# Where slot 0 of the next image pair is projected, and in which order VectorE masks scores and updates states

**Profile.** The page is one execution under the profiler, slowest core; times in us unless marked ns, Lnnn a source line. Parts: engine busy times, 40 slices in busy tenths (PEclk is TensorE's granted clock), DMA queues, the critical chain, the costliest instruction groups (busy, mean ns, idle before and its releaser), DMA issues.

```text
span 711.7 us, 21875 instructions
## 1 busy us (share of the span) xinstructions
PE 594.5 (84%) x8824; PEld 457.2 (64%) x8824; DVE 507.9 (71%) x1249; ACT 342.8 (48%) x652; POOL 359.7 (51%) x255
## 2 busy tenths in 40 slices
PE   3893489899988899899889899999888899866785
PEld 1482367757766677757767677757766677754564
DVE  1146768966787778966786768966787768957677
ACT  3742324466557533476556533476556522233343
POOL 0002735799139154899039044899039044879100
PEclk9996599999999999999999989999999989988899
DMA  5325101001151411001141411001150410000005
GB/s 181 126 86 145 59 2 61 2 2 60 61 121 61 91 32 62 2 2 66 64 112 61 91 32 61 3 2 67 59 116 2 90 32 2 2 2 1 1 2 120
DMA packets 77672, 38.13 MB, mean 54 GB/s; under 512 B 69382, under 2 KB 76166, under 8 KB 76294
## 3 DMA queue, kind: packets, MB, share of 16 engines
q1 hardware_dynamic: 77314, 36.02, 18.1%
q10 hardware_dynamic: 260, 0.72, 0.3%
HBM read 19.95 MB, written 16.78 MB: 52 GB/s over the span
## 4 chain that ended last, share of the span: by engine, by line
PE 42%; DVE 20%; POOL 16%; issue 15%; DMA 4%; ACT 2%; POOLq 1%; SPq 0%; DVEq 0%
POOL st L463 8%; PE ps L1223 6%; PE ps L1243 4%; PE pa L1170 4%; PE pa L1258 4%; POOL xn L467 4%; DVE st L749 4%; PE ps L1269 4%; PE pt L1279 3%; PE ps L1304 2%; PE ps L1213 2%; PE ps L1290 2%; PE ps L1312 2%; DVE st L756 2%; PE ps L1391 2%
## 5 line engine op out<-in xcount | busy, mean ns | idle before, releaser
L490 POOL TENSOR_TENSOR qk<-terms 128x256 f32<-128x256 f32 x64 | 47.9, 748 | 140.1 <-DVE terms L920 138.6
L463 POOL TENSOR_TENSOR st<-st,half 128x16 f32<-128x16 f32 x32 | 94.9, 2969 | 20.1 <-DVE st L758 19.8
L643 ACT ACTIVATE V<-pa 128x256 f32<-128x256 f32 x64 | 24.6, 384 | 151.5 <-DVE terms L920 151.5
L686 ACT ACTIVATE terms<-ps,b1t 128x512 f32<-128x512 f32 x128 | 80.6, 684 | 31.5 <-PE ps L1391 31.5
L458 POOL TENSOR_TENSOR xn<-X,st 128x1024 f32<-128x1024 f32 x23 | 43.8, 1903 | 79.4 <-DVE st L751 79.3
L1258 PE MATMUL pa<-wproj,xT 64*128 64x192 f32 x512 | 63.3, 367 | 24.4 <-ACT V L643 22.8
L786 DVE TENSOR_TENSOR taps<-ps,cst 126x320 f32<-126x320 f32 (+1 forms) x104 | 45.6, 480 | 51.1 <-PE ps L1223 50.8
L1424 PEld LDWEIGHTS pa<-w2t,terms 128*64 128x64 f32 x2048 | 75.7, 143 | 9.6 <-issue 1.3
L1424 PE MATMUL pa<-w2t,terms 128*64 128x64 f32 x2048 | 76.7, 228 | 0.0
L1391 PE MATMUL ps<-xT,w1t 64*128 64x256 f32 x512 | 76.0, 418 | 0.0
L1258 PEld LDWEIGHTS pa<-wproj,xT 64*128 64x128 f32 x512 | 43.9, 198 | 31.1 <-issue 26.8
(11 more groups left out here) (165 smaller groups left out, 1277.2 us busy)
## 6 DMA issues: line engine op xcount, KB each, us to landing
X<-h_scratch SPq DMA_DIRECT2D x32, 256.0 KB, 3.9
out_dram<-yraw SPq DMA_DIRECT2D x32, 256.0 KB
h_scratch<-strip SPq DMA_DIRECT2D x48, 160.0 KB, 1.8
sq<-in_x_dram SPq DMA_DIRECT2D x7, 1024.0 KB, 5.0
yraw<-in_x_dram SPq DMA_DIRECT2D x1, 1024.0 KB, 7.5
cos_t<-in_position_tables_dram SPq DMA_DIRECT2D x1, 1024.0 KB, 7.3
sin_t<-in_position_tables_dram SPq DMA_DIRECT2D x1, 1024.0 KB, 9.4
cst<-in_small_constants_dram ACTq DMA_DIRECT2D x1, 695.0 KB
```

What stands on the lines that cost most here:

```text
L463: nc.gpsimd.tensor_tensor(st[:, q, 4, :], st[:, q, 3, :], half[:, 0:2 * CQ], ALU.pow).then_inc(s_rstd, 1)
L490: nc.gpsimd.tensor_tensor(o[:, :, 0, :, :], a[:, :, 0, :, :], b[:, :, 0, :, :], ALU.subtract)
L686: nc.scalar.activation(hid[:, k % 2, h, :, :], ps[:, 2 * (k % 2):2 * (k % 2) + 2, 256 * h:256 * h + 256], ACT.Gelu_apprx_tanh, bias=b1t[:, ...
```

**Timings so far.**

| what | value |
|---|---|
| time, median of 3 runs | 712.97 us |
| profiled execution: its own time | 713.59 us |
| profiled execution: span | 711.7 us |
| TensorE matmuls busy | 594.5 us (84%) |
| VectorE busy | 507.9 us (71%) |
| ScalarE busy | 342.8 us (48%) |
| GpSimd busy | 359.7 us (51%) |
| chain that ended last | TensorE 42%, VectorE 20%, GpSimd 16%, issue 15% |

**Computes.**

```python
h = tok(x)                                      # dynamic 3x3 filter, 1024 tokens of 64 features
h = concat([cls_tok, h], axis=1)
h = h + attn(layernorm(h))
h = h + ffn(layernorm(h))

def attn(x):
    Q, K, V = rope(x @ W_Q), rope(x @ W_K, downscale=True), x @ W_V
    ret = einsum('bnd,bmd->bnm', Q, K) * D      # D: causal, 0.96875 ** distance
    return einsum('bnm,bmv->bnv', ret, V)

def ffn(x):
    weights = x @ wr + br
    idx = top_k(weights, k)                     # half of the tokens
    h = gelu(sel @ w1 + b1)
    y = (h @ w2 + b2) * w_sel
    return scatter(y) + x
```

**Patch.** Slot 0 of every pair but the first is projected into the first two banks of `ps` instead of `pa`, and TensorE does it ahead of the second layer's last step. It now waits for the gelu that last read those banks and for the first block of transposed tokens; slot 1 no longer waits for slot 0's rotation and V read. In each retention step VectorE masks the scores of slot k-2 before it updates the states of slot k-1, and the last piece of the pair before (`result`, two operations) moves from step 0 to step 1, behind the rotation of slot 1 and the states of slot 0.

```diff
-        projected = pa[:, :, :].rearrange("p u (e n) -> p (u e) n", e=2)[:, :, 0:192] \
-            .rearrange("p g (a c n) -> p g a c n", a=3, c=2)
+        def slot_view(banks):
+            return banks.rearrange("p u (e n) -> p (u e) n", e=2)[:, :, 0:192] \
+                .rearrange("p g (a c n) -> p g a c n", a=3, c=2)
...
+        def projected(j, t):
+
+            return slot_view(ps[:, 0:2, :] if t == 0 and pair(j) > 0 else pa[:, :, :])
...
                 for k in range(NSLOT + 3):
                     if 1 <= k < NSLOT:
                         rotate(j, k)
-                    if 1 <= k < NSLOT:
-                        states(j, k - 1)
                     if 0 <= k - 2 < NSLOT:
                         mask_scores(j, k - 2)
-                    if k == NSLOT:
+                    if 1 <= k <= NSLOT:
                         states(j, k - 1)
                     if 0 <= k - 3 < NSLOT:
                         add_residual(j, k - 3)
...
-                    if pair(j) > 0 and AHEAD + k < LR:
-                        result((j[0], j[1] - 1), AHEAD + k)
+                    if pair(j) > 0 and 1 <= k <= LR - AHEAD:
+                        result((j[0], j[1] - 1), AHEAD + k - 1)
...
             def project(j, t, fills=NFILL):
 
-                pe.wait_ge(s_yev, at((j[0], j[1] - 1), NQ, NQ))
-
                 pe.wait_ge(s_xte, at(j, 2 * NFILL, fills))
-
-                pe.wait_ge(s_rot, at(j, NSLOT, t))
-                pe.wait_ge(s_v, at(j, NSLOT, t))
+                if t == 0 and pair(j) > 0:
+                    pe.wait_ge(s_gelu, at((j[0], j[1] - 1), NH * NQ, NH * (NQ - 1)))
+                else:
+                    pe.wait_ge(s_yev, at((j[0], j[1] - 1), NQ, NQ))
+                if t > 1 or pair(j) == 0:
+                    pe.wait_ge(s_rot, at(j, NSLOT, t))
+                    pe.wait_ge(s_v, at(j, NSLOT, t))
...
                         last.then_inc(s_y, 1)
-                if more:
-                    project(nx, 0)
+                    if more and k == NQ - 1:
+                        project(nx, 0, fills=1)
```

More of the change, by code:

```diff
@@ L643, in read_v @@
                 nc.scalar.activation(V[:, t % VRING, :, :].rearrange("p c (g n) -> p g c n", g=4),
-                                     projected[:, :, 2, :, :], ACT.Copy).then_inc(s_v, 1)
+                                     projected(j, t)[:, :, 2, :, :], ACT.Copy).then_inc(s_v, 1)
             def read_fill(j, kind, n, bank):
@@ L914, in halves @@
                     return a.rearrange("p (u e) n -> p u e n", e=2)[:, :, e, :]
-                src = projected[:, :, 0:2, :, :].rearrange("p g a c n -> p g (a c n)")
+                src = projected(j, t)[:, :, 0:2, :, :].rearrange("p g a c n -> p g (a c n)")
                 to1, to2 = (a[:, ring, :].rearrange("p (g n) -> p g n", g=4) for a in (t1, t2))
@@ L1257, in project @@
                         us = slice(64 * u, 64 * u + 64)
-                        last = mm(projected[:, 2 * u:2 * u + 2, :, c, :], xT[us, 2 * t + c, :],
+                        last = mm(projected(j, t)[:, 2 * u:2 * u + 2, :, c, :], xT[us, 2 * t + c, :],
                                   wproj[us, :, :, :], start=True, stop=True)
```

**Forecast.** It took TensorE's order, with its waits at boundaries and in retention slots, to set the time: 6 to 8 us less at three boundaries and 10 us in the slots, about 17 us, giving 696 us, range 688 to 706.

**Outcome.** New time over old: 0.9705, so faster.

The changed kernel took 692.0 us (median, 690.27 to 693.61, 4 runs) against 713.03 us of the kernel before beside it (710.53 to 715.37): a ratio of 0.9705, 95% interval 0.9662 to 0.9749, 21.0 us less. The forecast was 696 us with a range of 688 to 706.

The account below looks back on a forecast made before the run.

Parts of the forecast that it names:

- The mask held the scores' banks: Plain retention slot: next scores' weight loads start right behind the mask; masking during VectorE's 0.84 us wait removes TensorE's 0.22 us gap.
- Its size, 10 us: Retention slots of four pairs: masking earlier gives about 3 us a pair, counted as 2.5, so 10 us in all.
- 8 plain slots at 0.17 us: Plain slots of each pair: each was to lose about 0.17 us of 3.35 us with the gap gone.
- five late slots at 0.35 us: Slots of each pair with a layer-norm sum, VectorE late: starting the sum earlier gives back about 0.35 us each.
- the one whose wait the forecast quoted, 0.87 us: A slot with a layer-norm sum: TensorE waits 0.87 us for V; about 0.35 us was to come back.
- Slot 1 starts earlier by 2.0 us at a boundary: Boundary between pairs: slot 1 follows its read directly, at about 247.3 us instead of 249.29, 2.0 us earlier.
- The push of the last network step by one projection: Boundary: projecting slot 0 first delays the last network step by at most one projection, 0.92 us.
- The moved result piece (two VectorE operations of the pair before) adds up to 0.8 us: Boundary: the moved piece stops holding up slot 1's rotation, making the gain perhaps 2.8 us instead of 2.0.
- 6 to 8: Three boundaries between pairs together: 6 to 8 us less, from 2.0, perhaps 2.8 us at each.
- the wait of 1.97 us: Boundary: TensorE idles 1.97 us until slot 0 is rotated and its V read, before slot 1 starts.
- The strongest way to slower: Network's end delayed, and VectorE without slack makes slots wait on rotation, some 0.1 us over 64 slots: about 719 us; slower, chance 0.04.

**Why the prediction was right, and where its terms were off.**

The forecast said about 17 us less, 696 us; the measured gain was 21.0 us, 692.0 us. The main cause is that TensorE waits less, in two places, and each was run without the other. Masking the scores ahead of the states, with nothing else changed, took the kernel from 713.85 to 703.4 us, as most retention slots got 0.23 or 0.52 us shorter. Projecting slot 0 into other banks ahead of the last network step (and moving the result piece), with the old order of masks and states, took it to 704.87 us, as the three boundaries between pairs got 2.5 to 3.2 us shorter, some of it through a higher clock. A boundary is here the stretch from the start of the network's last first-layer step to the start of slot 4's projection.

**The mask held the scores' banks: right.** The forecast read that the next scores' weight loads started 0.12 us behind the end of the mask, after a gap of 0.22 us on TensorE, while VectorE had idled 0.84 us ahead of the states. In the changed kernel the mask ends 0.8 us early, the gap is gone, and a plain slot (one without layer-norm work on VectorE) takes 3.12 us instead of 3.35. In both programs the scores of a slot wait for the semaphore of the mask before, though the profile puts the gap down to "issue". That the mask was the cause was shown by an added VectorE operation of 0.33 us ahead of it: in the old order the plain slots of 3.35 us grew to 3.67, in the new order none grew. The granted clock was 1.00 in slots 4 to 15 of every pair in both kernels, so the clock has no part in this.

**Its size, 10 us: near, by the luck of two errors that cancel.** The forecast counted 8 plain slots at 0.17 us and five late slots at 0.35 us per pair, cut to 2.5 us. Between slots 4 and 15 of a pair five plain slots gained 0.23 us, and two that follow a late slot were at 3.12 us already. Of four late slots, those with a layer-norm sum or variance on VectorE, three gained 0.52 us, and the one whose wait the forecast quoted, 0.87 us, gained nothing. There VectorE takes a variance and a sum in successive slots; it was busy for 3.96 of the slot's 4.06 us before, and had no idle time to give. The two operations in the kernel before:

```profile
281.54 1.21 DVE L756 TENSOR_REDUCE st<-yraw 128x16 f32<-128x1024 f32 x1
...
285.60 1.22 DVE L749 TENSOR_REDUCE st<-X 128x16 f32<-128x1024 f32 x1
```

The gain is 5 x 0.23 + 3 x 0.52 = 2.7 us per pair, 10.7 us for four.

**Slot 1 starts earlier by 2.0 us at a boundary: right.** The forecast had slot 1 no longer wait for slot 0's rotation and V read, and follow the read of the last network result. The last first-layer step in the kernel before:

```profile
241.32 1.13 PE L1391 MATMUL ps<-xT,w1t 64*128 64x256 f32 x8
```

From its start to the start of slot 1's projection it was 249.29 - 241.32 = 7.97 us before and 244.82 - 238.65 = 6.17 us after, 1.8 us less, and the same to 0.01 us at all three boundaries. The push of the last network step by one projection came as forecast: it starts 4.0 us behind that first-layer step, where it was 3.0. Most of the gain comes from the other banks: with slot 0 projected into them in its old place, behind the last step, a boundary took 16.6 us on the mean, against 18.8 before and 15.9 in the changed kernel.

**The moved result piece (two VectorE operations of the pair before) adds up to 0.8 us: wrong.** With the piece put back in its old step, slot 4 started 0.12 us earlier at the boundaries at full clock, not 0.8 us later. In either place one projection waits 1.28 us, that of slot 3 or that of slot 2.

**What the sum lacked: the clock.** Boundaries gained 2.46, 3.02 and 3.16 us, 8.6 us instead of 6 to 8. Before the change TensorE did little behind the network, and then ran slow. Projections of slots 1 and 2 at the second boundary, before:

```profile
408.77 1.65 PE L1258 MATMUL pa<-wproj,xT 64*128 64x192 f32 x8 [1.96 <-ACT V L643]
...
412.38 1.65 PE L1258 MATMUL pa<-wproj,xT 64*128 64x192 f32 x8
```

Stretches there, before (us; busy time by engine; then granted clock, DMA share, GB/s):

```profile
405.90:408.80 2.90, 0.94 (x10) 0.67 (x10) 1.94 (x4) 0.38 (x1) 0.51 (x1) 0.92 0.00 0
408.80:414.80 6.00, 5.79 (x36) 4.58 (x36) 3.63 (x9) 0.87 (x2) 3.14 (x4) 0.50 0.39 87
414.80:418.00 3.20, 2.83 (x34) 2.17 (x36) 2.54 (x8) 0.87 (x2) 1.42 (x2) 0.94 0.00 0
```

and after:

```profile
396.00:399.00 3.00, 2.42 (x48) 1.95 (x46) 1.35 (x3) 0.95 (x3) 0.65 (x1) 1.00 0.06 13
399.00:405.60 6.60, 4.27 (x50) 3.30 (x50) 5.61 (x12) 1.51 (x5) 3.12 (x5) 1.00 0.16 37
```

TensorE was busy 0.94 of 2.90 us, and was then granted 0.50, the lower of its two levels (1.2 of 2.4 GHz), for 6 us: projections of slots 1 and 2 took 1.65 us instead of 0.92. The forecast's rows show the wait of 1.97 us, but it priced the work behind it at full clock. After the change the clock stays at 1.00 through all three boundaries; so it does with the projection ahead and the old order of masks and states, while with the new order alone it fell to 0.50 at all three. The Trainium skill, "TensorE: Matmul & The Clock Gate", section "What's actually happening", says that the throttled level is the default and that activity releases it. The trace agrees: the 2.90 us with little work are followed by 0.50, and the 6.00 us in which TensorE was busy for 5.79 by 0.94 and then 1.00.

What the clock alone was worth can only be estimated. The 1.8 us by which slot 1 starts earlier are the wait, which is what the forecast had. Up to slot 4 another 0.7, 1.2 and 1.4 us came in, least at the first boundary, where before the change only slot 2's projection took 1.65 us and slot 1's still 0.92. In a run whose boundaries differ in nothing but the clock, a stretch at 0.57 cost 0.9 us. So the estimate is about 1 us of clock in a boundary's gain; no run separates it from the rest.

The strongest way to slower, that VectorE without slack would make every slot wait on rotation, did not come: in plain slots the projection waits for nothing, and with masks first even 0.33 us more work per slot on VectorE left them at 3.12 us.

About 1 us of the gain lies outside the slots and boundaries, and is left unexplained; the runs of the kernel before alone spread over 5 us.

**What to carry to other kernels.**

On an engine that runs in program order, an operation whose inputs are ready should not stand behind one that waits, when its end frees a buffer for another engine: the idle time ahead of the waiting operation looks like slack, but is part of the loop's period. To see it, ask what starts right behind the end of a short operation, and how long that operation had been ready. At a seam between two stages, a first tile in banks of its own lets the second tile start without waiting for the first one's readers, and a seam that keeps TensorE at work can also save the stretch at the lower clock: here the projection behind the last step, in the same other banks, left TensorE a wait of 2.29 us and the lower clock at two of three boundaries, and the projection ahead of it at none.

**What the runs showed of the hardware.**

The two result operations on VectorE take 0.69 us alone and GpSimd's addition 0.73 us. Where they meet, the one that starts later takes longer. VectorE, then GpSimd, in the changed kernel:

```profile
247.43 1.05 DVE L999 TENSOR_TENSOR yraw<-yraw,wsel 128x512 f32<-128x512 f32 x1
248.52 1.10 DVE L1004 TENSOR_TENSOR yraw<-yraw,base 128x512 f32<-128x512 f32 x1
```

```profile
247.21 0.73 POOL L495 TENSOR_TENSOR qk<-terms 128x256 f32<-128x256 f32 x1 [1.59 <-DVE terms L925]
247.90 1.17 POOL L496 TENSOR_TENSOR qk<-terms 128x256 f32<-128x256 f32 x1
```

GpSimd's first addition, which starts ahead, keeps its 0.73 us; the three operations behind it each start inside the one before, on the other engine, and take 0.36 to 0.44 us more. The Trainium skill, "SBUF — State Buffer", section "SBUF: two separate sides", says that a VectorE operation with two SBUF inputs and a GpSimd operation that reads SBUF exclude each other from a shared port pair, and that the first to start holds it; the rows agree. A mask, which reads one of its inputs from PSUM, was not slowed: the one at 256.80 us took 0.68 us beside an addition that started at 256.96 us, and the one mask of that trace that met no GpSimd operation took 0.69 us.

The clock fell after less than full idleness (0.94 us of work in 2.90 us, above), and not at every boundary of one kernel: with the result piece in its old step it stayed at 1.00 at two boundaries and fell at the third, with the same instructions in the same order.
